# The D * x term of a selective-scan layer as diagonal matmuls instead of ScalarE copies into PSUM

## What was changed

The copies of stage `dx` on ScalarE, which started `psY` with D * x, are gone. At setup, VectorE builds eight diagonal 128x128 matrices `ddiag` from `dcol`, and stage `dx` is now one of TensorE: eight float32 matmuls of `ddiag` with `xs` start psY. It stands ahead of `yo` in TensorE's list, and both now stand ahead of `F2`. In ScalarE's list `Osq` moves ahead of `bd`. The two matmuls that once initialised psY are gone as well.

```diff
--- before.py
+++ after.py
@@ -83,8 +83,7 @@
         cb = sb("cb", [P, ND])
         abc = sb("abc", [P, CH, NH])
         dtb = sb("dtb", [NH, 1])
-        dcol = sb("dcol", [P, NZ])
-        y_init = sem("y_init")
+        ddiag = sb("ddiag", [P, NZ, P])
         bd = sb("bd", [P, NZ, P])
         nhalf = sb("nhalf", [P, 1])
         rhsA = sb("rhsA", [64, 2, NH * P], BF16)
@@ -106,6 +105,7 @@
             w2t = sb0("w2t", [P, KC, C])
             bn = sb0("bn", [P, 5, C])
             bnv = sb0("bnv", [P, KC])
+            dcol = sb0("dcol", [P, NZ])
             rmsw = sb0("rmsw", [P, DIN // P])
             gx = sb0("gx", [P, 2, KC, L])
             gst = sb0("gst", [P, KC, 2, 6])
@@ -227,6 +227,8 @@
                     v.wait_ge(a_s, 6 + KC)
                     nc.vector.tensor_tensor(bn[:, 3, :], bn[:, 3, :], bn[:, 0, :], ALU.mult).then_inc(d_s, 1)
                     v.wait_ge(d_s, 1)
+                    for d in range(NZ):
+                        nc.vector.tensor_scalar(ddiag[:, d, :], ident[:, :], dcol[:, d:d + 1], None, ALU.mult)
                     for dk in range(NZ):
                         v.wait_ge(t_s, dk + 2)
                         nc.vector.scalar_tensor_tensor(wcf[:, dk, :], gps[dk][:, :], rmsw[:, dk:dk + 1], bn[:, 3, :], ALU.mult, ALU.mult)
@@ -294,12 +296,12 @@
         DTV, WEND = range(2)
         dts = tha
 
-        PE_ORDER = "e0 xa xb e1 gb a0 F1 a1 F2 yo d0 a2 Oss Oout d1 a3 F3 d2 st F4 d3 F5".split()
+        PE_ORDER = "e0 xa xb e1 gb a0 F1 a1 dx yo F2 d0 a2 Oss Oout d1 a3 F3 d2 st F4 d3 F5".split()
         PE_FILL = {(0, "F1"): "z0 z1", (0, "F2"): "z2 n0 n1", (0, "F3"): "z3 n2 n3 z4", (0, "F4"): "z5 z6", (0, "F5"): "z7",
                    (1, "F2"): "b0 b1 b2 b3", (1, "F4"): "dt x0", (1, "F5"): "dT x1",
                    (2, "F1"): "x2", (2, "F2"): "x3", (2, "F3"): "cs x4", (2, "F4"): "x5", (2, "F5"): "x6",
                    (3, "F1"): "x7", (3, "F2"): "t3 x8"}
-        ACT_ORDER = "e0 e1 a0 F0 bd dx Osq F1 a1 F2 a2 F6 a3 F3 F4 F5".split()
+        ACT_ORDER = "e0 e1 a0 F0 Osq bd F1 a1 F2 a2 F6 a3 F3 F4 F5".split()
         ACT_FILL = {(0, "F1"): "z0 z1", (0, "F2"): "z2", (0, "F6"): "n0 n1", (0, "F3"): "z3 z4", (0, "F4"): "n2 n3 z5 z6", (0, "F5"): "z7",
                     (1, "F2"): "b0 b1 b2 b3", (1, "F4"): "dt x0", (1, "F5"): "x1",
                     (2, "F0"): "h0", (2, "F1"): "x2 h1 p1", (2, "F2"): "x3 h2", (2, "F3"): "cs x4 h3", (2, "F4"): "x5 h4", (2, "F5"): "we x6",
@@ -324,7 +326,7 @@
                     units += [("z", u) if u[0] == "z" else ("A", u) for u in fill(PE_FILL, c, s)]
                 elif s[0] == "O":
                     units.append(("O", f"{s[1:]}_{(c - 1) % CH}"))
-                elif s not in ("yo", "d0", "d1", "d2", "d3"):
+                elif s not in ("dx", "yo", "d0", "d1", "d2", "d3"):
                     units.append(("B", f"{s}_{c}"))
         bank_of = {u: i % NR for i, u in enumerate(units)}
         PRO, FIRST, STEADY, LAST, END = range(5)
@@ -370,7 +372,7 @@
         actA = Count(sem("act_a"), sum((act_names.get(u, []) for u in flat(ACT_ORDER, ACT_FILL)), []))
         actP = Count(sem("act_p"), "abs e et0 et1 wend".split())
         actZ = Count(sem("act_z"), [f"th{d}" for d in range(NZ)])
-        actB = Count(sem("act_b"), per_chunk("E0", "E1", "n0", "x0", "bd0", "bd1", "dx", "n1", "x1", "n2", "x2", "n3", "x3"))
+        actB = Count(sem("act_b"), per_chunk("E0", "E1", "n0", "x0", "bd0", "bd1", "n1", "x1", "n2", "x2", "n3", "x3"))
         actO = Count(sem("act_o"), per_chunk("sq"))
         poolA = Count(sem("pool_a"), sum(([f"ve{c}", f"r{c}", f"nu{c}", f"nm{c}"] for c in range(CH)), []))
         poolP = Count(sem("pool_p"), ["s0"])
@@ -664,10 +666,13 @@
                         if g == 0:
                             pe.wait_ge(rhs_in[c % 2], 16 * (2 * t + c // 2 + 1))
                         mm = nc.tensor.matmul(out[:, :], csN[0:51, p, tok], rhsA[0:51, c % 2, g * 512:(g + 1) * 512], start=True, stop=True)
+                    if s == "dx":
+                        prev(dveO, pe, t, "yg", c)
+                        for d in range(NZ):
+                            mm = nc.tensor.matmul(psY[:, d * P:(d + 1) * P], ddiag[:, d, :], xs[:, p, d, tok], start=(d % 4 == 0), stop=False, skip_group_check=True)
                     if s == "yo":
                         dveB.wait(pe, t, f"ce_{c}")
                         actB.wait(pe, t, f"bd1_{c}")
-                        actB.wait(pe, t, f"dx_{c}")
                         for q in range(NZ):
                             mm = nc.tensor.matmul(psY[:, q * P:(q + 1) * P], bd[:, q, :], ce[:, q, :], start=False, stop=False, skip_group_check=True)
                     if s[0] == "d" and s != "dx":
@@ -695,9 +700,6 @@
                             mm = nc.tensor.matmul(out[:, :], yb[:, d, :], wcf[:, d, :], start=(d == 0), stop=(d == NZ - 1))
                     peO.inc(mm, f"{s[1:]}_{c}")
 
-                for i in range(2):
-                    mm = nc.tensor.matmul(psY[:, i * 512:(i + 1) * 512], ones[:, :], wcf[:, 0, :], start=True, stop=True)
-                mm.then_inc(y_init, 1)
                 walk(pe, PE_ORDER, PE_FILL, stage_a, stage_z, stage_b, stage_o)
 
             @block.scalar
@@ -793,15 +795,6 @@
                         actB.inc(nc.scalar.activation(es[:, g % 2], bank("B", f"{s}_{c}")[:, :], ACT.Relu, scale=-1.0), f"n{g}_{c}")
                         actB.wait(act, t, f"n{g}_{c}")
                         actB.inc(nc.scalar.activation(es[:, g % 2], es[:, g % 2], ACT.Exp, scale=-1.0), f"x{g}_{c}")
-                    if s == "dx":
-                        if mode == FIRST and c == 0:
-                            act.wait_ge(y_init, 1)
-                        prev(dveO, act, t, "yg", c)
-                        if c == 0:
-                            dveA.wait(act, t, f"s{NZ-1}")
-                        for d in range(NZ):
-                            ins = nc.scalar.activation(psY[:, d * P:(d + 1) * P], xs[:, p, d, c * P:(c + 1) * P], ACT.Copy, scale=dcol[:, d:d + 1])
-                        actB.inc(ins, f"dx_{c}")
                     if s == "bd":
                         if c:
                             dveO.wait(act, t, f"sa_{c-1}")
```

## What the kernel has to compute

```python
xBC = silu(conv(...) + conv1d_b)
xh = xBC[..., :D_INNER].reshape(Bb, Ltok, NHEADS, HEADDIM)
def step(h, inp):                       # per token
    h = h * dA[..., None, None] + einsum('bh,bhp,bs->bhps', dtt, xt, Bt)
    y = einsum('bhps,bs->bhp', h, Ct)
_, ys = lax.scan(step, h0, xs)
y = ys.transpose(1, 0, 2, 3) + D[None, None, :, None] * xh
y = y.reshape(Bb, Ltok, D_INNER) * silu(z)
y = y * rsqrt(mean(y * y, -1, keepdims=True) + EPS) * rms_w
out = einsum('bld,cd->blc', y, out_proj_w)
```

## Where the time went without the edit

| what | us |
|---|---|
| time, median of 3 (4543.23 to 4544.6) | 4544.32 |
| the profiled execution: its time | 4543.23 |
| its span in the trace | 4541.4 |
| TensorE busy in the span | 3935.6 (87%) |
| VectorE busy | 2715.8 (60%) |
| ScalarE busy | 1835.2 (40%) |
| GpSimd busy | 764.6 (17%) |

### Its profile

The page is one execution under the profiler, slowest core; times in us unless marked ns, Lnnn a source line. Parts: engine busy times, 40 slices in busy tenths (PEclk is TensorE's granted clock), DMA queues, the critical chain, the costliest instruction groups (busy, mean ns, idle before and its releaser), DMA issues. The chain is left out here.

```text
span 4541.4 us, 53782 instructions
## 1 busy us (share of the span) xinstructions
PE 3935.6 (87%) x18140; PEld 2748.1 (61%) x18140; DVE 2715.8 (60%) x5232; ACT 1835.2 (40%) x3226; POOL 764.6 (17%) x985
## 2 busy tenths in 40 slices
PE   2699999999999999999858999999812999999998
PEld 1566665666666666666535666666512777777776
DVE  5576666766666676666625666666674554555553
ACT  1355555555555555555422222222101444444442
POOL 3111121111111211112110000000011122222221
PEclk9799999999999999999979999999855999999999
DMA  8322322322222222222120111111202555555553
GB/s 317 105 96 84 104 98 85 112 85 93 99 91 102 94 101 96 85 103 94 66 90 10 60 65 58 58 57 48 76 34 62 151 151 136 160 155 154 146 138 84
DMA packets 162507, 454.46 MB, mean 100 GB/s; under 512 B 21784, under 2 KB 24168, under 8 KB 161856
## 3 DMA queue, kind: packets, MB, share of 16 engines
q1 hardware_dynamic: 143824, 402.47, 25.7%
q0 software_dynamic: 18416, 48.55, 5.0%
HBM read 372.00 MB, written 79.44 MB: 99 GB/s over the span
## 5 line engine op out<-in xcount | busy, mean ns | idle before, releaser
L588 PE MATMUL ring<-xnh,wt 128*128 128x512 f32 x1152 | 490.3, 426 | 19.1 <-DVE rr L994 8.3
L589 PE MATMUL ring<-xnl,wt 128*128 128x512 f32 x1152 | 462.1, 401 | 0.0
L590 PE MATMUL ring<-xnh,wt 128*128 128x512 f32 x1152 | 461.3, 400 | 0.0
L695 PE MATMUL ring<-wcf,yb 128*128 128x512 f32 x1024 | 459.7, 602 | 0.0
L976 DVE TENSOR_TENSOR es<-es,gm 128x512 f32<-128x512 f32 x256 | 185.8, 726 | 391.6 <-ACT es L795 391.6
L936 DVE SCALAR_TENSOR_TENSOR cv<-raw,cw,cv 128x512 f32<-128x512 f32 x432 | 344.3, 797 | 92.7 <-ACT cv L771 77.2
L1854 ACT CAST wdh<-wdr 128x1024 fp32r<-128x1024 f32 x176 | 184.2, 1048 | 472.4 <-PE psD L1839 288.9
L695 PEld LDWEIGHTS ring<-wcf,yb 128*128 128x128 f32 x1024 | 191.5, 192 | 217.0 <-issue 217.0
L1924 DVE TENSOR_TENSOR wdl<-wdr,wdh 128x1024 fp32r<-128x1024 f32 x176 | 215.3, 1224 | 177.7 <-ACT wdh L1854 177.7
L1952 DVE TENSOR_TENSOR al<-av,ah 128x512 fp32r<-128x512 f32 (+1 forms) x176 | 121.8, 692 | 325.6 <-ACT ah L1871 325.6
L588 PEld LDWEIGHTS ring<-xnh,wt 128*128 128x128 f32 x1152 | 224.2, 195 | 132.9 <-issue 52.1
(11 more groups left out here) (309 smaller groups left out, 8140.9 us busy)
## 6 DMA issues: line engine op xcount, KB each, us to landing
wt<-win_split SPq DMA_DIRECT2D x288, 512.0 KB, 3.2
wdr<-in_w_down SPq DMA_DIRECT2D x176, 512.0 KB, 3.7
wur<-in_w_up SPq DMA_DIRECT2D x32, 682.5 KB, 5.0
rows<-xrow SPq DMA_DIRECT2D x64, 272.0 KB, 2.1
gx<-in_x_ch SPq DMA_DIRECT2D x8, 2048.0 KB, 14.1
xc<-in_x_ch SPq DMA_DIRECT2D x16, 1024.0 KB, 4.9
xres<-in_x_tok SPq DMA_DIRECT2D x64, 256.0 KB, 3.6
tokens<-xres SPq DMA_DIRECT2D x64, 256.0 KB, 2.1
```

Source lines behind the costliest of these rows:

```text
L588: nc.tensor.matmul(out[:, :], wt[:, s, 0, q], xnh[:, i, :], start=(i == 0), stop=False)
L589: nc.tensor.matmul(out[:, :], wt[:, s, 0, q], xnl[:, i, :], start=False, stop=False)
L590: mm = nc.tensor.matmul(out[:, :], wt[:, s, 1, q], xnh[:, i, :], start=False, stop=(i == KC - 1))
L695: mm = nc.tensor.matmul(out[:, :], yb[:, d, :], wcf[:, d, :], start=(d == 0), stop=(d == NZ - 1))
```

## A guess before measuring

TensorE was taken to bound the first layer. Added matmuls 120, filled waits -50, yo's wait +15 and clock -20 gave +65 us, 4609, leaned to 4603 us for an earlier es; range 4560 to 4645.

## Timing with the edit

Change in run time: +0.51%.

| | before | after |
|---|---|---|
| time, median of 6 (us) | 4544.94 (4543.23 to 4548.93) | 4570.91 (4564.00 to 4575.73) |
| ratio to before, 95% interval | | 1.0051 (1.0041 to 1.0062) |
| span of the profiled execution (us) | 4541.4 | 4569.1 |
| last matmul into psY starts at (us) | 2311.8 | 2339.1 |

The changed kernel is 26 us slower, 0.5%. The last of the within-chunk matmuls of the first layer starts 27.3 us later and the span is 27.7 us longer, so practically all of it arises in the first layer. The same stretch of the windows view, up to that point, now reads as follows; the earlier trace rows hold the one of before (the columns are the same: length, busy us of TensorE, weight loads, VectorE, ScalarE and GpSimd, then granted clock). Two of the 64 chunks have their `yo` ahead of 252 us and so lie outside it, in both kernels.

The account below looks back on a forecast made before the run.

Parts of the forecast that it names:

- The direction: Whole kernel: the change makes it slower, chance 0.87, with 0.09 for faster and 0.04 for within 0.2%.
- what TensorE gets back: First layer, TensorE: about 50 us back from filled waits and 20 us from a clock held up more.
- TensorE sets the pace of the first layer: First layer: TensorE is busy for 1905.31 of 2061 us, so only some 156 us are idle.
- Eight float32 matmuls: Each of 64 chunks: the added matmuls hold TensorE 1.88 us, 120 us more work on the path setting the end.
- Two waits: TensorE: sum-of-squares matmul's wait on GpSimd (26.0 us) nearly goes, tn transposes' wait (26.7 us) is filled; together about 50 back.
- The reasons given for them: The square moves ahead of the copies and bd; tn transposes stand behind dx and yo, filling their wait for VectorE.
- yo's new wait for ce: Where F1 is empty, yo, now ahead of F2, waits about 1 us for ce, some 15 us in all.
- es comes earlier: ScalarE's shorter queue brings es earlier; for this the forecast leans from 4609 to 4603 us.
- The clock: First layer, TensorE: fewer idle stretches may hold the clock up more, worth 82 us at most; 20 us taken.
- The strongest case against: First layer: ScalarE's lighter load removes 60% of 238 us idle time and lost clock, about 4522 us; chance of faster 0.09.

## Afterwards

### Why the prediction was wrong

The direction was right. The prediction said +59 us (4603 for 4544), and +26 us was measured: less than half. What failed is the size of what TensorE gets back for the added matmuls.

**What was right.** TensorE sets the pace of the first layer, with 1905 of 2061 us busy. Eight float32 matmuls of 128x128 by 128x128 per chunk were priced at 1.88 us, 120 us in all; in the trace they take 122.3 us for the 62 chunks in the window, each record counted until the next one starts. Two waits were said to go, on GpSimd's sums of squares and of the transposes of tn: they fell from 26.0 to 6.3 us and from 26.7 us to none. The reasons given for them hold less well. The wait on the sums fell to 6.3 us already when the copies alone were taken off, without moving the square. The wait of the transposes went by the move of dx and yo ahead of F2, but that move gained nothing: with F2 put back in front, the kernel took 4568.6 us against 4570.9.

**The step that failed: what TensorE gets back.** The terms for idle time and for the clock were both too small.
- Idle time. The prediction took back 50 us for the two waits, gave 15 for yo's new wait for ce, and leaned 6 us lower because es comes earlier: 41 us net. TensorE's idle time fell by 58.5 us, from 155.7 to 97.2. The new wait was larger than forecast, 37.2 us: once in nearly every block it was 2.23 us and not 1. The wait of gb (the product of B and C) for VectorE to add up the state grew by 11.1 us. But the wait on es fell from 31.4 to 11.4 us, where 6 had been given for it, and two waits that the sum left out shrank: that of the matmuls preparing es, for VectorE to read a bank, from 20.0 to 10.7, and that of a second set of transposes in F2 from 13.5 to none. Three smaller ones, 20.6 us together, went as well. All stood in the waits view of the kernel before, the one on es as TensorE's largest in this layer. The prediction priced the two waits next to the moved stages and hardly the rest.
- The clock. The prediction took 20 us. TensorE's work apart from the new matmuls took 36.8 us less, while the granted clock went from 0.96 to 0.98 (levels of 1.2 and 2.4 GHz, averaged): 156.2 us of its busy time stood at the lower level before, 81.9 after. The price of low clock stood in the row of before, 4% of 2061 us or 82 us, and the change about halved it.

Against the forecast of 59 us, idle time gave back 17.5 us more and the clock 16.8 us more, and the matmuls cost 2.3 us more: 59 - 17.5 - 16.8 + 2.3 = 27.0 us, the growth in the trace.

**The main cause of +26 us**, in the order in which single steps were measured, as two terms that partly cancel. Taking ScalarE's copies off, with nothing in their place and all lists as before, made the kernel about 38 us faster (4506.7 us). Moving the square ahead of bd as well changed nothing to be seen (4509.0 us). Adding the eight matmuls and their setup then cost 56 to 60 us (4568.6 us), half of the 116.8 us that they take there. The idle time of TensorE fell from 134.4 to 94.9 us with that step, and the rest of its work took 15.3 us less, which leaves 62 us between the two traces. Moving dx and yo ahead of F2 added nothing beyond the spread (4570.9 us).

**The terms do not add up independently.** The 38 us of ScalarE's relief were seen only without the matmuls: the changed kernel with ScalarE's eight copies per chunk kept, into a scratch tile and ahead of the square as before, took 4572.0 us, no different from 4570.9 within some 8 us. In part the relief and the matmuls remove the same waits. Those for es and for the sums of squares were 57.4 us before and 17.7 after, and 36.7 us with matmuls and copies both. The 19 us that the relief still took off them were partly made up by longer waits for ce and st (8.5 us); why nothing of the rest shows in the time is open. That yo no longer waits for the copies is common to all the changed versions and was not tried apart.

**The matmuls as filler.** In the changed order, with yo ahead of F2, the kernel without the matmuls took 4583.8 us, 10 to 13 us more than with them. There yo waited 122.3 us for ce and bd, TensorE was idle for 184.0 us, the clock was 0.95, and the work other than the matmuls took 47.5 us more. With the matmuls ahead of it, yo waited 38 us, and the clock was 0.98. With the matmuls issued twice the kernel took 4605.7 us, 35 us for 111 us of further work, as idle time fell to 52.3 us and the clock rose to 0.99. So 110 to 120 us of work on the pacing engine that does not depend on ce or bd cost 56 to 60, -13 to -10 or 35 us, depending on the order and on what else TensorE had to do.

The Trainium skill's page "TensorE: Matmul & The Clock Gate", section "What's actually happening", says that the throttled clock is the default and that activity releases it. The traces agree in the order of their clocks: over the first layer the kernels with 184, 156, 97 and 52 us of idle time on TensorE had 0.95, 0.96, 0.98 and 0.99. Idle time alone does not fix it: with F2 back ahead of dx and yo, TensorE was idle for 94.9 us at 0.97.

**The strongest case against** in the prediction was that the lighter ScalarE removes 60% of idle time and lost clock, for a time of 4522 us. Nothing like it happened through ScalarE: its relief alone left the clock at 0.96 and took 35 us of the idle time, for 4506.7 us without the matmuls.

### What to carry to other kernels

Work added to the engine that sets the pace is not priced at its length while that engine still has short waits between its pieces: list all waits that stand behind the place of insertion, not only the ones that the change was thought to touch, and count the clock lost over the stretch as a second pot that denser work draws on. Here some 120 us of matmuls cost 60 us. Price a removal and an addition together, since both may remove the same wait: relief worth 38 us alone was worth nothing that could be seen once the added work stood there. When a stage is moved up in a fixed order, look at what it then waits for: yo ahead of F2 with nothing before it stood waiting for 122 us, and a 2 us group of ready matmuls ahead of it took up most of that.

### What the runs showed of the hardware

Leaving the diagonal matmuls, 122 us of work, out of the changed kernel made it 10 to 13 us slower, which I had not expected at all. A part of that is the clock: the 992 yo records took 179.5 us (mean 355 ns) without the matmuls ahead of them and 131.6 us (289 ns) with them, for the same operands, as this row of the kernel without them shows.

```profile
L678 PE MATMUL yacc<-ce,bd 128*128 128x128 f32 x992 | 179.5, 355 | 122.3 <-DVE ce L958 107.6 <-ACT bd L809 14.7
```

No long pause went before the fall. In the 8 us that end at 992, TensorE was busy for 4.96 us, and its two waits were 0.72 us (for xw) and 2.31 us (yo for ce); in the next 8 us, in which it was always busy, the granted clock averages 0.80 (windows of the same kernel):

```profile
984.00:992.00 8.00, 4.96 (x28) 3.40 (x26) 7.93 (x14) 6.83 (x11) 2.73 (x2) 0.98 0.49 164
992.00:1000.00 8.00, 8.00 (x44) 6.59 (x45) 6.62 (x11) 2.97 (x5) 2.59 (x3) 0.80 0.01 2
```
